# A graph attention layer: TensorE's loop over heads written out, and one join and one copy moved ahead

**Profile.** One profiled execution on the slowest core, in us unless ns is written; L12 is line 12 of the kernel. 1 busy time (PEld: TensorE's weight loads), 2 busy tenths in 40 slices (PEclk: granted clock), 3 DMA queues, 4 the chain that ended last, 5 costly groups with the idle time before them and its releaser, 6 DMA issues. The chain is left out here.

```text
span 2637.7 us, 88246 instructions
## 1 busy us (share of the span) xinstructions
PE 2460.6 (93%) x39896; PEld 2313.8 (88%) x39896; DVE 2304.5 (87%) x2225; ACT 2177.1 (83%) x2611; POOL 2.9 (0%) x18
## 2 busy tenths in 40 slices
PE   5899899999999999989999989999899999999997
PEld 2444599999999999989999989999899999999997
DVE  5576799898899898898899898998998899989887
ACT  1288898898888898888889788889889889889885
POOL 0000000000000000000000000000000000000000
PEclk9999999999999999999999989999999999999998
DMA  6678764445655446665456564456564455332210
GB/s 192 190 224 271 255 211 165 169 141 198 230 201 179 159 161 210 212 209 187 140 177 216 175 233 164 139 179 220 173 238 156 146 197 196 130 127 84 90 59 34
DMA packets 261105, 463.93 MB, mean 176 GB/s; under 512 B 14664, under 2 KB 186696, under 8 KB 242248
## 3 DMA queue, kind: packets, MB, share of 16 engines
q1 hardware_dynamic: 260688, 457.55, 51.1%
HBM read 387.71 MB, written 69.80 MB: 173 GB/s over the span
## 5 line engine op out<-in xcount | busy, mean ns | idle before, releaser
L1098 PE MATMUL ps<-shared 128*128 128x130 f16 x36864 | 2167.6, 222 | 119.0 <-issue 79.4
L1098 PEld LDWEIGHTS ps<-shared 128*128 128x128 fp8e4 x36864 | 2143.9, 98 | 125.8 <-issue 125.6
L478 ACT ACTIVATE shared<-s1b,n 128x1024 int8<-128x1024 f32 x864 | 916.6, 1137 | 23.0 <-PE ps L1098 23.0
L478 ACT ACTIVATE shared<-z,n 128x1024 int8<-128x1024 f32 x864 | 915.2, 1137 | 18.3 <-PE ps L1098 18.3
L745 DVE TENSOR_TENSOR shared<-shared,adjt 128x2048 int32<-128x2048 int32 x288 | 658.8, 2287 | 155.9 <-ACT shared L478 155.5
L753 DVE TENSOR_TENSOR shared<-shared,adjt 128x2048 int32<-128x2048 int32 x288 | 657.9, 2284 | 0.0
L733 DVE TENSOR_SCALAR shared<-s1b,sc 128x1024 int8<-128x1024 f32 x288 | 203.1, 747 | 51.1 <-PE ps L1098 51.1
L474 ACT CAST z<-ps 128x512 int32<-128x512 f32 x120 | 69.7, 581 | 204.8 <-PE ps L1006 204.7
L733 DVE TENSOR_SCALAR shared<-z,sc 128x1024 int8<-128x1024 f32 x288 | 203.0, 747 | 0.0
L641 DVE TENSOR_SCALAR adj_f<-adj_in 128x2048 uint8<-128x2048 int32 x144 | 175.7, 1220 | 13.6 <-PE ps L1006 12.8
L1070 PE MATMUL ps<-shared 128*128 128x512 f32 x384 | 168.8, 596 | 0.0
(11 more groups left out here) (104 smaller groups left out, 639.0 us busy)
## 6 DMA issues: line engine op xcount, KB each, us to landing
shared<-v_scratch SPq DMA_DIRECT2D x144, 1040.0 KB, 7.7
adj_in<-in_adj_dram SPq DMA_DIRECT2D x144, 1024.0 KB, 7.7
adjt_scratch<-z SPq DMA_DIRECT2D x120, 256.0 KB, 6.9
adjt<-adjt_scratch SPq DMA_DIRECT2D x30, 1024.0 KB, 9.1
v_scratch<-z SPq DMA_DIRECT2D x12, 1040.0 KB, 6.2
z<-in_x_dram SPq DMA_DIRECT2D x48, 256.0 KB, 3.0
s1b<-negs_scratch SPq DMA_DIRECT2D x24, 512.0 KB, 6.5
z<-negs_scratch SPq DMA_DIRECT2D x24, 512.0 KB, 7.8
```

The source lines that it names most:

```text
L478: return act.activation(cmp_i8[s % 3][:, c * IB:(c + 1) * IB], s1b[n % 2], ACT.Sign, bias=n2[:, h, s * SEG + c:s * SEG + c + 1])
L1098: return pe.matmul(ps[:, r // PER_BANK, at:at + REG], m[:, c * IB + t * P:c * IB + (t + 1) * P], V[hp][:, s * SEG + c, sg], start=first, s ...
```

**Old kernel.**

- time, median of 3 runs: 2634.32 us (2628.94 to 2643.45)
- the profiled execution: time, span: 2639.51 us, 2637.7 us
- TensorE (PE) busy: 2460.6 us, 93% of the span
- VectorE (DVE) busy: 2304.5 us, 87%
- ScalarE (ACT) busy: 2177.1 us, 83%
- mean granted TensorE clock: 0.975 of full speed
- mask products of TensorE (L1098): 36864, busy 2167.6 us

**Computes.**

```python
# x (6144, 512) f32, adj (6144, 6144) int32 of 0 and 1, W (8, 512, 64), a1 and a2 (8, 64)
h = einsum('ni,hif->hnf', x, W)
s1 = einsum('hnf,hf->hn', h, a1)
s2 = einsum('hnf,hf->hn', h, a2)
scores = leaky_relu(s1[:, :, None] + s2[:, None, :], negative_slope=0.2)
scores = where(adj[None] > 0, scores, -9e15)
out = einsum('hnm,hmf->hnf', softmax(scores, axis=-1), h)
out = elu(transpose(out, (1, 0, 2)).reshape(6144, 512))
return layernorm(x + out)
```

**Patch.** TensorE's two nested loops over blocks and pairs of heads, and the loop of the last block, become one sequence of 48 heads in the program text, with all waits on constants. The semaphore `passed_pe`, which nothing waited for, goes. On VectorE the join of a finished head's first three banks moves from ahead of the next head's second positive mask to right behind its first negative mask, and so ahead of a cast and, once in eight heads, of two additions. On ScalarE the copy of the low halves of these banks comes behind three comparisons of the next head's second segment, and no longer behind four.

```diff
@@ ScalarE, over the heads
                         for c in ACT_TILES:
-                            if s == 1 and n and c == 4:
+                            if s == 1 and n and c == 3:
                                 low_parts(n - 1, 0)
                             i = compare(n, s, c)
@@ VectorE, over the heads
                 for s in range(NSEG):
                     if n or s >= MADE - 1:
-                        if s == 1 and n:
-                            join(n - 1, 0)
                         if n or s >= MADE:
                             take_positive(n, s)
                         if s == 1 and n:
...
                         take_negative(n, s)
+                        if s == 0 and n:
+                            join(n - 1, 0)
                     if b < NB - 1 and s % 2 == 0:
                         cast_unit(UNITS + UPH * n + s // 2)
@@ TensorE
             def turn_unit(g, parity):
                 pe.wait_ge(adj_cast, g + 1)
-                if not isinstance(g, int) or g >= 2:
+                if g >= 2:
                     pe.wait_ge(adj_evac, g - 1)
-                pe.sem_inc(passed_pe, 1)
...
-            def head(b, h2, hp, produce):
-                n = b * NH + h2 * 2 + hp
+            def head(n):
+                hp = n % 2
                 for s in range(NSEG):
                     q = n * NSEG + s
                     pe.wait_ge(pos_done, q + 1)
                     if s % 2 == 0:
-                        pe.wait_ge(v_loaded[hp][s // 2], (b * (NH // 2) + h2) * 16 + 16)
+                        pe.wait_ge(v_loaded[hp][s // 2], n // 2 * 16 + 16)
                     if s == 0:
                         pe.wait_ge(evac_a, n + 1)
-                    pe.sem_inc(passed_pe, 1)
...
                     i.then_inc(seg_used, 1)
-                    if produce and s % 2 == 0:
-                        turn_unit(b * UNITS + h2 * (2 * UPH) + UNITS + UPH * hp + s // 2, (UPH * hp + s // 2) % 2)
-
-            with pe.Fori(0, NB - 1) as b:
-                with pe.Fori(0, NH // 2) as h2:
-                    for hp in range(2):
-                        head(b, h2, hp, True)
-            with pe.Fori(0, NH // 2) as h2:
-                for hp in range(2):
-                    head(NB - 1, h2, hp, False)
+                    g = UNITS + n * UPH + s // 2
+                    if s % 2 == 0 and g < NB * UNITS:
+                        turn_unit(g, g % 2)
+
+            for n in range(NHEADS):
+                head(n)
```

More of the change, by code:

```diff
@@ L254, in bass_gat @@
         flag_set = sem("flag_set")
-        passed_pe = sem("passed_pe")
         g_first_out = sem("g_first_out")
```

**Forecast.** TensorE was taken to bound the stretches between turns of its loop, with VectorE hardly shorter. From 2634 us, 121 us for stands and slow products went and 22 us came back: 2535 us, range 2505 to 2575.

**Outcome.** The edit saved 2.9% of the run time.

The changed kernel takes 2557.41 us (median; 2556.04 to 2558.17) against 2633.73 us before (a median of four executions, the three of the table above and one more): a ratio of 0.9705, 95% interval 0.9677 to 0.9733, or 76 us less. The forecast was 99 us less, 2535 us in a range of 2505 to 2575. The profiled execution took 2557.07 us, its span is 2555.3 us, and the mean granted clock of TensorE rose from 0.975 to 0.99.

The account below looks back on a forecast made before the run.

Parts of the forecast that it names:

- The turn of the loop costs, not the waits at a boundary: TensorE, behind every second head: stands 3.6 us for nothing the trace shows, although the join it needs has landed.
- 24 turns, 79 us of stands and 42 us of slow products, 121 us in all: TensorE's loop written out: about 79 us of idle time and 24 x 1.76 = 42 us of slow products go.
- The moves of join and copy keep the join from becoming the next wait, and cost nothing: VectorE and ScalarE order: no work added; should shorten TensorE's 19.6 us of waits for the join.
- 22 us given back because the turns are VectorE's time to catch up: TensorE's waits for VectorE's negative masks: 3 to 4 us taken back for each of six blocks, about 22 us.
- The forecast time: Whole kernel: 2535 us, range 2505 to 2575; faster by over 0.5% given 0.94.
- A busy share of 96%: VectorE, busy 346.7 of 380 us before: squeezed by 5%, that is 96%, in order, with waits on ScalarE between.
- The rival of the forecast: Straight program stalls once more in each head without a turn, 24 x 5.4 = 129 us, about 2763 us; slower given 0.03.

**Why the forecast held, and where its sum was off.**

The main cause: TensorE's loop went back 22 times, and each time TensorE stood 3 to 4 us and then worked slowly. Written out, with the join and the copy left where they were, the kernel takes 2536.64 us against 2630.16 before in the same group of runs, 93.5 us less. What the other half of the change does is a loss: with the copy of the low halves behind three comparisons the written-out kernel takes 2557 us, with the join moved or not, which is the 76 us that were measured.

1. **The turn of the loop costs, not the waits at a boundary: right.** Before, 22 of the 24 even heads began with a stand of 3.1 to 4.1 us, mostly for nothing that the trace named, although odd heads had the same register waits and no such stand. Going back is what they share: the loops go back 22 times, there are 22 stands, and none at the one boundary of pairs that the program falls through. With a loop over five blocks left, and the register waits in the heads of these blocks, there were four stands at four turns (2568.95 us). The instruction queue loaded 47 packets of 16 KB less in the straight program, two for each turn when the 1000 instructions that went with the loops are taken off, which fits a stream of instructions that is dropped and fetched anew. The trace of the kernel before also has the times of these packets: at each of the 22 turns one is recorded within 0.5 us before and 1 us behind the start of the stand, and at the way out none within 2.5 us. The packet at the stand of 3.61 us took about 1.4 us (an estimate from its 2.2% of the 16 engines' time in 4 us), so that its transfer alone does not fill the stand; what the rest of it is, no run shows. The Trainium skill ("Runtime: NRT & Kernel Launch", section "Instruction fetch mechanics") says that prefetch is sequential and that a taken branch out of the pages held forces a fetch before execution goes on. On the fetch at a branch the trace agrees, with the 22 stands and a packet at the start of each.

2. **24 turns, 79 us of stands and 42 us of slow products, 121 us in all: right in the sum.** The loop goes back 22 times and not 24, and the 79.4 us of "issue" held a wait of 9.6 us at the entry into the heads that is no turn and still takes 8.9; but three turns, 10.2 us, were put down to a positive mask, so that the stands, with short waits right behind them, come to 80.0 us (76.8 + 3.2). The products' busy time fell by 39.6 us; by the timeline some 38 of it stood behind the turns. Together 119.6 us. The windows view of the kernel before shows the slow products at one turn (busy us of PE, PEld, DVE, ACT and POOL, clock, DMA share, GB/s):

```profile
1182.93:1189.40 6.47, 6.46 (x82) 6.35 (x83) 6.43 (x8) 3.32 (x4) 0.00 (x0) 0.74 0.97 300
```

   Behind a stand of 3.61 us TensorE's mean granted clock is 0.74 of its full 2.4 GHz, between its levels of 1.2 and 2.4, and 82 products take 6.46 us. Behind the stands of 0.99 us in the changed kernel 256 products took 14.83 us, 57.9 ns each.

3. **The moves of join and copy keep the join from becoming the next wait, and cost nothing: wrong.** This is the step that failed. The waits for the join did fall, from 19.6 to 13.0 us, but the copy behind three comparisons asks for accumulators that TensorE completes only halfway through the last segment, and ScalarE, which works in order, stands for them in every usual head (one of the first five blocks, without the statistics that the first two heads of a block have beside them). What follows is a chain through three engines, in the timeline of the changed kernel (start us, us, instruction, idle before it and its releaser; L552 is the copy, L744 the positive mask, L752 the negative one, L559 the beginning of ScalarE's negative part, the two activations for the elu that need VectorE's quotient, L810):

```profile
1240.50 0.66 ACT L552 ACTIVATE z<-ps 128x585 f32<-128x585 f32 x1 [1.58 <-PE ps L1095]
...
1244.30 2.29 DVE L744 TENSOR_TENSOR shared<-shared,adjt 128x2048 int32<-128x2048 int32 x1 [0.74 <-ACT shared L477]
...
1260.42 0.63 ACT L559 ACTIVATE z<-z 128x512 f32<-128x512 f32 x1 [2.15 <-DVE z L810]
...
1267.98 2.29 DVE L744 TENSOR_TENSOR shared<-shared,adjt 128x2048 int32<-128x2048 int32 x1 [1.87 <-ACT shared L477]
...
1279.78 2.28 DVE L752 TENSOR_TENSOR shared<-shared,adjt 128x2048 int32<-128x2048 int32 x1
...
1282.21 14.83 PE L1095 MATMUL ps<-shared 128*128 128x130 f16 x256 [0.99 <-DVE shared L752]
```

   ScalarE stands 1.58 us for TensorE; its comparisons of the second segment end late, and VectorE waits 0.74 us for them; VectorE's quotient comes late, and ScalarE waits 2.15 us for it before it may go on to the fifth segment's comparisons; VectorE waits 1.87 us for those; and the last negative mask reaches TensorE 0.99 us late. In the next head TensorE is later by that much, and the pattern repeats. Two runs cut the chain at different places. With the copy behind four comparisons and the join still moved, TensorE's wait is 0.16 us in a usual head, all its waits for negative masks are 22.8 us and not 50.8, and the time is 2532.04 us. With the copy left behind three and ScalarE's negative part moved behind the fifth segment's comparisons, the wait is gone from the usual heads, 2.5 us are left in all, and the time is 2504.19 us.

4. **22 us given back because the turns are VectorE's time to catch up: too little, and for a reason that holds only in part.** Between the two kernels the waits for negative masks grew by 41.1 us and those for the join fell by 6.6, so about 35 us were given back; 119.6 - 35 is the 82.4 us between the spans of the two traces, within 3 us. With the order of before VectorE needed no turns to catch up: with the program written out and neither move made, its negative masks cost TensorE 6.5 us in all, less than the 9.7 before. With both moves made the turns did give time back: in the looped kernel those waits are 23.9 us, written out 50.8. But what needed the time was the order of work and not its amount: with the negative part later TensorE ran a head of 45.17 us without a gap, with VectorE 43.59 us busy in it. A busy share of 96% was taken for a limit, and it was none; the order of work between ScalarE and VectorE was.

5. **The forecast time.** 2535 us is what the kernel takes with the turns gone and the copy left behind four comparisons: 2532.04 us with the join moved, 2536.64 without. The change measured 2557.41 since its copy costs some 20 to 25 us. The sum did hold a loss of 22 us, put down to VectorE's load, where the moves made one of 35; that it brought the forecast nearer is luck.

The rival of the forecast, that a straight program would stall once more in each head that had no turn, 2763 us, has nothing for it: the changed kernel has no stand at a boundary of its usual heads.

**What to carry to other kernels.**

In this kernel each turn of a loop with a long body cost a stand of 3 to 4 us, which the trace put down to "issue" or to an instruction that merely ended meanwhile. To find such a cost, count the stands against the number of times that the loop goes back, look for one boundary that it falls through, and compare the packets of the instruction queue. An earlier place for a step in an in-order engine is only earlier if its input is there: read on the engine that gets the step what it waits for now, since a stand there moves everything behind it, and may come out two engines later. A busy share of 96%, as VectorE had here, is no proof that an engine sets the pace; move a wait, with all work kept, and see whether the period follows.

**What the runs showed of the hardware that was not expected.**

Going back in TensorE's program, to a body of 1536 mask products or of four times as many, cost a stand of 3.1 to 4.1 us and about two 16 KB packets on the instruction queue, one of them recorded at the start of the stand. Behind the stands the products were slow too: at a mean granted clock of 0.74, 82 of them took 6.46 us. The waits on register values in the same loop cost nothing that the trace shows: heads with them and without follow each other at 46.04 us. In the straight program the instruction queue loaded 315 packets, and no wait of the products in the changed kernel is put down to "issue".
